# Six feature banks used as three pairs, with the exponential and the clamp over 128x1024

**Profiler page.** The page is one execution under the profiler, slowest core; times in us unless marked ns, Lnnn a source line. Parts: engine busy times, 40 slices in busy tenths (PEclk is TensorE's granted clock), DMA queues, the critical chain, the costliest instruction groups (busy, mean ns, idle before and its releaser), DMA issues.

```text
span 335.4 us, 6772 instructions
## 1 busy us (share of the span) xinstructions
PE 318.4 (95%) x1994; PEld 220.8 (66%) x1994; DVE 275.7 (82%) x547; ACT 227.4 (68%) x409; POOL 110.0 (33%) x117
## 2 busy tenths in 40 slices
PE   5987999999999999999899999999999999999995
PEld 2543455554655657677677777777777777787774
DVE  4798989998999897669779887888778888878884
ACT  1556988889889885766566766666666666666660
POOL 7672134263362463127472211131201213111220
PEclk9599999999999998799999999999999999999999
DMA  7634142443433300021210211221122212013011
GB/s 211 184 91 98 30 118 71 119 89 110 107 88 108 108 0 2 0 64 35 63 33 33 66 31 59 70 48 46 34 62 63 64 33 59 35 32 93 31 63 31
DMA packets 18997, 22.51 MB, mean 67 GB/s; under 512 B 2976, under 2 KB 13728, under 8 KB 18880
## 3 DMA queue, kind: packets, MB, share of 16 engines
q1 hardware_dynamic: 18976, 22.26, 24.0%
HBM read 14.84 MB, written 1.11 MB: 48 GB/s over the span
## 4 chain that ended last, share of the span: by engine, by line
PE 87%; DVE 4%; ACT 4%; issue 2%; DMA 1%; SPq 0%; ACTq 0%
PE feat_ps L974 27%; PE mix_ps L992 14%; PE x_ps L992 13%; PE feat_ps L857 7%; PE kv_ps L870 6%; PE at_ps L877 6%; PE feat_ps L861 4%; PE mix_ps L901 2%; PE feat_ps L826 2%; DVE proj_st L494 2%; ACT exps L733 1%; PE mix_ps L887 1%; DMA x_all<-x 1%; PE kv_ps L960 1%; PE kv_ps L999 1%
## 5 line engine op out<-in xcount | busy, mean ns | idle before, releaser
L780 ACT ACTIVATE feats<-feat_ps,b_s 128x512 f32<-128x512 f32 x128 | 88.1, 688 | 66.0 <-PE feat_ps L974 64.6
L540 DVE SCALAR_TENSOR_TENSOR feats<-exps,feat_ps 128x512 f32<-128x512 f32 x128 | 84.5, 680 | 9.3 <-ACT exps L733 6.1
L733 ACT ACTIVATE exps<-feat_ps 128x512 f32<-128x512 f32 x128 | 74.7, 612 | 15.7 <-PE feat_ps L861 8.5
L447 POOL TENSOR_TENSOR feats<-feats 128x512 f32<-128x512 f32 x26 | 33.8, 1299 | 128.3 <-DVE feats L669 128.3
L650 DVE CAST qk_hi<-feats 128x512 fp32r<-128x512 f32 x64 | 44.4, 694 | 28.7 <-ACT feats L780 28.6
L974 PE MATMUL feat_ps<-qk_hi,w_hi 128*128 128x512 f32 (+1 forms) x128 | 52.2, 408 | 0.0
L974 PE MATMUL feat_ps<-qk_lo,w_hi 128*128 128x512 f32 (+1 forms) x128 | 50.9, 398 | 0.0
L974 PE MATMUL feat_ps<-qk_hi,w_lo 128*128 128x512 f32 (+1 forms) x128 | 50.8, 397 | 0.0
L652 DVE TENSOR_TENSOR qk_lo<-feats,qk_hi 128x512 fp32r<-128x512 f32 x64 | 44.9, 702 | 2.8
L655 DVE TENSOR_TENSOR qk_lo<-feats,qk_hi 128x512 fp32r<-128x512 f32 x64 | 43.9, 686 | 0.0
L794 ACT CAST qk_hi<-feats 128x512 fp32r<-128x512 f32 x64 | 39.1, 611 | 0.0
(11 more groups left out here) (114 smaller groups left out, 454.8 us busy)
## 6 DMA issues: line engine op xcount, KB each, us to landing
exps<-gates_dram SPq DMA_DIRECT2D x32, 256.0 KB, 3.1
w_raw<-wcat SPq DMA_DIRECT2D x8, 512.0 KB, 3.6
stack<-qk_hi SPq DMA_DIRECT2D x64, 64.0 KB, 2.0
stack<-qk_lo SPq DMA_DIRECT2D x32, 64.0 KB, 2.1
out<-res SPq DMA_DIRECT2D x4, 256.0 KB, 3.6
feats<-proj SPq DMA_DIRECT2D x1, 768.0 KB, 8.3
x_all<-x SPq DMA_DIRECT2D x2, 256.0 KB, 3.3
x_all<-x SPq DMA_DIRECT2D x1, 512.0 KB, 6.0
```

What stands on the lines that cost most here:

```text
L540: dve.scalar_tensor_tensor(out=feats[:, u % FR, :], in0=exps[:, u % RING, :], scalar=1.0, in1=feat_ps[:, u % RING, :], op0=ALU.min, op1=AL ...
L733: act.activation(exps[:, u % RING, :], feat_ps[:, u % RING, :], ACT.Exp, bias=-1.0).then_inc(exp_done, 1)
L780: act.activation(gel[:, c, :], feat_ps[:, c, :], ACT.Gelu_apprx_tanh, bias=b1_s[:, e, c:c + 1]).then_inc(gelu_done, 1)
```

**Old kernel.**

| | before |
|---|---|
| median of 3 runs | 341.41 us (337.46 to 348.14) |
| span of the profiled execution | 335.4 us |
| PE, PEld busy | 318.4 us (95%), 220.8 us (66%) |
| DVE, ACT, POOL busy | 275.7 us (82%), 227.4 us (68%), 110.0 us (33%) |
| granted TensorE clock, mean | 0.980 |

**Reference program.**

```python
x = x + attn(layernorm(x)); x = x + ffn(layernorm(x))

# attn
q, k, v = split(x @ W_qkv.T)                     # heads: b h n 8
q_p = elu(einsum('bhnd,hdf->bhnf', q, proj)) + 1
k_p = elu(einsum('bhnd,hdf->bhnf', k, proj)) + 1
kv = einsum('bhnf,bhnd->bhfd', k_p, v)
attn = einsum('bhnf,bhfd->bhnd', q_p, kv)
z = 1 / (einsum('bhnf,bhf->bhn', q_p, k_p.sum(axis=2)) + 1e-8)
return (attn * z) @ W_out.T + b_out

# ffn
topk_w, topk_idx = top_k(softmax(x @ w_router), 2)
h = gelu(einsum('te,ieh->tih', x, w1) + b1)
out = einsum('tih,ihe->tie', h, w2) + b2         # summed with the top-2 weights
```

**Modification.** Six PSUM banks and six `exps` tiles form three pairs, and twelve `feats` tiles replace eight. The exponential and the clamp run once for two units. Key-value sums, their transposes and attention sums share one bank, `sum_ps`; the rounds run in groups of four key-value rounds and two attention rounds. The copy of the experts' high part moves from ScalarE to GpSimd. The loops over the batches are written out, the semaphore increments between waits go, and the expert stage finds its banks among the six. Two small tiles move into `exps`.

```diff
-RING = 4
-FR = 8
+RING = 6
+FR = 12
...
-        xnT = exps[:, 0:2, :]
+        xnT = exps[:, 4:6, :]
...
-        gate_T = sb("gate_T", [E, 2, GT])
-        res = sb("res", [P, TG, D])
+        gate_T = exps[0:E, 3:5, :]
+        res = exps[:, 2, :].rearrange("p (t d) -> p t d", d=D)
...
-        kv_ps = ps("kv_ps", [P, 512])
-        at_ps = ps("at_ps", [P, 512])
+        sum_ps = ps("sum_ps", [P, 512])
         mix_ps = ps("mix_ps", [P, 512])
-        x_ps = ps("x_ps", [P, 512])
+        aux_ps = feat_ps[:, 2, :]
+        x_ps = feat_ps[:, 1, :]
+        hid_at = (3, 4, 5, 0)
...
+        def used_by(n):
+
+            u = n % U
+            return n // U * U + (u + 1 if u < 8 else 8 + (u - 8) // 2 * 2 + 2)
...
+            def split_of(e):
+                k = e % 2
+                pool.wait_ge(w_in[k], e // 2 * 16 + 16)
+                pool.tensor_copy(w_hi[:, :, e, :], w_raw[:, k, :, :]).then_inc(whi_done, 1)
+                pool.wait_ge(whi_done, e + 1)
+                pool.tensor_tensor(w_lo[:, :, e, :], w_raw[:, k, :, :], w_hi[:, :, e, :].bitcast(F32),
+                                   ALU.subtract).then_inc(wlo_done, 1)
+
...
-            def body(b, k, r, units, tail, norm):
+            for b in range(B):
                 for u in range(U):
-
-                    dve.wait_ge(exp_done, b * U + (u + 1))
-                    if not (isinstance(b, int) and b * U + u < FR):
-                        dve.wait_ge(feat_used, b * U + (u + 1 - FR))
-
-                    dve.scalar_tensor_tensor(out=feats[:, u % FR, :], in0=exps[:, u % RING, :], scalar=1.0,
-                                             in1=feat_ps[:, u % RING, :], op0=ALU.min, op1=ALU.max
-                                             ).then_inc(feat_done, 1)
-                    if norm and u == 0:
-                        l2_stats_of(b - 2, k)
-                    if norm and u == 1:
+                    n = b * U + u
+                    if u % 2 == 0:
+                        dve.wait_ge(exp_done, n + 2)
+                        if n >= FR:
+                            dve.wait_ge(feat_used, used_by(n + 1 - FR))
+                        at, to = n % RING, n % FR
+                        dve.scalar_tensor_tensor(out=feats[:, to:to + 2, :], in0=exps[:, at:at + 2, :], scalar=1.0,
+                                                 in1=feat_ps[:, at:at + 2, :], op0=ALU.min, op1=ALU.max
+                                                 ).then_inc(feat_done, 2)
+                    if b >= 2 and u == 0:
                         l2_mv_of(b - 2)
-                    if tail and u == 6:
+                    if b >= 1 and u == 4:
                         den_of(b - 1)
-                    if tail and u == 7:
+                    if b >= 1 and u == 5:
                         rden_of(b - 1)
-                    if tail and u == 8:
+                    if b >= 1 and u == 6:
                         attn_of(b - 1)
-                    if tail and u == 15:
-                        if isinstance(b, int):
+                    if b >= 1 and u == 14:
+                        if b == 1:
                             dve.wait_ge(xb_done, 1)
-                        x1_of(b - 1, 1 - k)
-
-            batches(dve, body)
-
-            l2_stats_of(B - 2, 0)
+                        x1_of(b - 1, 1 - b % 2)
+                    if b >= 1 and u == 15:
+                        l2_stats_of(b - 1, 1 - b % 2)
...
+            def kvT_of(b):
+                act.wait_ge(feat_used, b * U + 8)
+                act.copy(kvT[:], sum_ps[:, 0:2 * F]).then_inc(kvT_sb, 1)
+
+            def kvz_of(b):
+                act.wait_ge(kvz_ps, b + 1)
+                src = sum_ps[:, 2 * F:4 * F].rearrange("p (s h l c) -> p l s h c", s=2, h=HG, l=2)
+                dst = kv_z[:].rearrange("p (s l h) c -> p l s h c", s=2, l=2)
+                for l in range(2):
+                    cp = act.copy(dst[:, l, :, :, SLOT * l:SLOT * l + SLOT], src[:, l])
+                cp.then_inc(kvz_sb, 1)
+
+            act.wait_ge(pool_set, 4)
+            for b in range(B):
                 for u in range(U):
-                    if units:
-                        act.wait_ge(feat_mm, b * U + (u + 1))
-                        act.activation(exps[:, u % RING, :], feat_ps[:, u % RING, :], ACT.Exp,
-                                       bias=-1.0).then_inc(exp_done, 1)
-                    if is_first(b) and u == 1:
+                    n = b * U + u
+                    if u % 2 == 0:
+                        at = n % RING
+                        act.wait_ge(feat_mm, n + 2)
+                        act.activation(exps[:, at:at + 2, :], feat_ps[:, at:at + 2, :], ACT.Exp,
+                                       bias=-1.0).then_inc(exp_done, 2)
+                    if b == 0 and u == 1:
                         v_of(CH - 1)
-                    if tail and u == 5:
+                    if b >= 1 and u == 5:
                         atT_of(b - 1)
-                    if norm and u == 10:
-                        xn2T_of(b - 2)
-                    if units and u in (2, 3):
-
-                        w = u - 2
-                        act.wait_ge(w_in[k], r * 16 + 16)
-                        act.copy(w_hi[:, w, b, :], w_raw[:, k, w, :]).then_inc(whi_done, 1)
-                    if units and u == 11:
-                        act.wait_ge(feat_used, b * U + 8)
-                        act.copy(kvT[:], kv_ps[:, 0:2 * F]).then_inc(kvT_sb, 1)
-                    if tail and u == 12:
-                        attnT_of(b - 1)
-                    if units and u == 13:
-                        act.wait_ge(kvz_ps, b + 1)
-                        src = kv_ps[:, 2 * F:4 * F].rearrange("p (s h l c) -> p l s h c", s=2, h=HG, l=2)
-                        dst = kv_z[:].rearrange("p (s l h) c -> p l s h c", s=2, l=2)
-                        for l in range(2):
-                            cp = act.copy(dst[:, l, :, :, SLOT * l:SLOT * l + SLOT], src[:, l])
-                        cp.then_inc(kvz_sb, 1)
-
-            act.wait_ge(pool_set, 4)
-            batches(act, body)
+                    if u == 13:
+                        if b >= 1:
+                            attnT_of(b - 1, mix_ps)
+                        kvT_of(b)
+                        if b >= 2:
+                            xn2T_of(b - 2, sum_ps)
+                    if u == 15:
+                        kvz_of(b)
...
-            def feature(k, u):
-                bank = u % RING
+            def feature(b, u):
+                n, k = b * U + u, b % 2
+                bank = n % RING
+                if n >= RING and u % 2 == 0:
+                    pe.wait_ge(feat_done, n - RING + 2)
...
+            def kv_rounds(b, us):
+
+                pe.wait_ge(feat_done, b * U + us[-1] + 1)
+                for u in us:
+                    g, j = u // 2, u % 2
+                    at = (b * U + u) % FR
+                    for h in range(HG):
+                        mm = pe.matmul(sum_ps[32 * h:32 * h + 32, (g // 2) * F:(g // 2 + 1) * F],
+                                       v_z[:, b % 2, j, HG * g + h, :], feats[:, at, h * F:(h + 1) * F],
+                                       start=(g % 2 == 0 and j == 0), stop=(g % 2 == 1 and j == 1))
+                    mm.then_inc(feat_used, 1)
+
+            def attn_rounds(b, gs):
+
+                pe.wait_ge(feat_done, b * U + 8 + 2 * gs[-1] + 2)
+                for g in gs:
+                    at = [(b * U + 8 + 2 * g + i) % FR for i in range(2)]
+                    for h in range(HG):
+                        mm = pe.matmul(sum_ps[32 * h:32 * h + 32, (g // 2) * N:(g // 2 + 1) * N],
+                                       kv_z[:, HG * g + h, :], feats[:, at[h // 2], (h % 2) * N:(h % 2 + 1) * N],
+                                       start=(g % 2 == 0), stop=(g % 2 == 1))
+                    mm.then_inc(feat_used, 2)
+
+            def kvz_of(b):
+                pe.wait_ge(kvT_sb, b + 1)
+                for s in range(2):
+                    mm = pe.transpose(sum_ps[:, (2 + s) * F:(3 + s) * F], kvT[:, s * F:(s + 1) * F], ident_s[:])
+                mm.then_inc(kvz_ps, 1)
...
-            def body(b, k, r, units, tail, norm):
-                if not is_first(b):
+            for b in range(B):
+                if b:
+                    k, r = b % 2, b // 2
                     pe.wait_ge(stack_in[k], r * (12 * 16) + 12 * 16 * k)
-                for u in range(U):
-                    if is_first(b) and u == 2:
-                        pe.wait_ge(lo_done, CH)
-                    if is_first(b) and u < 8 and u % 2 == 0:
-                        pe.wait_ge(stack_first[u // 2], 3 * 16)
-                    if units:
-                        if not (isinstance(b, int) and b * U + u < RING):
-                            pe.wait_ge(feat_done, b * U + (u + 1 - RING))
-                        feature(k, u)
-                    if is_first(b) and u == 0:
+                for q in range(U // 2):
```

(66 more changed lines are left out.)

**After the run.** Run time went down by 3.1%.

The changed kernel takes 327.82 us (median of 4 runs, 327.28 to 329.3); beside it the kernel before took 339.91 us (median of 4, 337.46 to 348.14). The ratio is 0.9691 with a 95% interval of 0.9628 to 0.9754: faster by 3.1%. Executions with a lower granted clock, as the one at 348.14 us, are left out of every ratio but not out of the medians, so 327.82 / 339.91 is not the ratio. The profiled spans went from 335.4 to 324.6 us.

A forecast was written before the change was run, and what follows sets the result against it. VectorE was taken to set the rate, TensorE close behind. Ten us saved by clamps, less 4 for waiting, less 1 to fill the first pair, plus 1 for fewer switches, made some 6 us: 335 us, range 328 to 344.

The forecast's parts named there:

- VectorE sets the rate, with TensorE close behind: Batch loop before the change: VectorE, busy 16.25 of 18.00 us (90%), was taken as the limit, TensorE nearly so.
- The chain of waits: Profile of the kernel before: drawn through TensorE, with short gaps, its feature matmuls waiting for VectorE to return a bank.
- The wide clamp and exponential: Elementwise work per pair: clamp 1222 instead of 1378 ns, exponential 1012 instead of 1224 ns; clamps save 1.25 us a batch.
- The saving of 0.156 us a pair: VectorE's clamp: one over 1024 columns instead of two over 512 saves 0.156 us, eight times a batch.
- the ten of the sum: Clamp saving over eight batches: 1.25 us each, ten us in all, before losses are taken off.
- Fewer switches return about 1 us: TensorE's short rounds: grouping them means fewer switches between them, returning about 1 us in the whole kernel.
- 4 less: Waiting from three circulating pairs and the end-of-batch chain: 0.45 us a batch given back, nearly 4 us in all.
- a tight chain over the shared bank: End of a batch: sums and transposes in one bank force TensorE, ScalarE, TensorE, ScalarE, TensorE in series; within the 0.45 us.
- ScalarE no limit: Copy of w_hi moved from ScalarE to GpSimd: ScalarE was not the limit; no gain was priced for it.
- The expert stage stayed as it was: Expert stage behind the batches: TensorE-bound, forecast to stay as it is.

**Why the prediction was wrong.**

The changed kernel took 327.82 us where 335 us was forecast, with a range of 328 to 344, and 0.9691 of the kernel before, where the forecast amounts to 0.981. The direction was right, the size and above all the cause were not. Below, a batch is the steady interval between two of VectorE's residual adds in the middle of the kernel, 12.97 us before and 11.29 us after. A round is a group of four TensorE matmuls, each into 32 columns of the array, that sums over the clamped features, and a block is one or more rounds in a row.

The main cause: the changed kernel runs its rounds in 4 blocks a batch where there were 11. Each block costs TensorE 0.35 us for the change between the full width of the array and its 32-column tiles and back. That was shown in bare matmuls that waited for nothing: alternating, a full-width feature matmul and a round took 0.78 us, grouped 0.43. With the rounds taken apart again in the changed kernel, into 9 blocks, a batch rose from 11.29 to 12.86 us and the time to 1.0065 of before. With only the key-value rounds put in fours in the kernel before, a batch fell from 12.97 to 12.01 us.

- "VectorE sets the rate, with TensorE close behind" is the step that failed. It rested on VectorE's 90% busy share and on feature matmuls that seemed to wait for VectorE. TensorE set the rate, with the changes of tiling in it. With exponentials and clamps cut back to 128x512, the changed kernel still does a batch in 11.30 us, VectorE 99.4% busy, with the 16 clamps that the kernel before had in 12.97 us. In the kernel before VectorE was kept waiting for the rest. The chain of waits, which lay on TensorE, was right.
- The wide clamp and exponential, 10 us in the forecast, brought nothing in the changed kernel (11.29 against 11.30 us a batch). The clamp's width is worth 0.10 to 0.25 us a batch there, and the exponential's costs 0.09 to 0.24. The saving of 0.156 us a pair came from the mean durations of single instructions; in a row a narrow clamp takes 0.644 and a wide one 1.187 us, 0.10 us less a pair. The even batches did fall by 10.1 us in all, near the ten of the sum. That is luck, since the gain came from the blocks.
- "Fewer switches return about 1 us", in the whole kernel, is the mis-sized term. Five of the seven saved blocks, put back in the changed kernel, cost 1.57 us in every batch (12.86 against 11.29), 9.4 us over the six even ones.
- "4 less", for three pairs that circulate and for a tight chain over the shared bank, took 0.45 us a batch to be lost in waiting. VectorE's idle time fell instead, from 1.13 to 0.36 us a batch. The six banks carried the blocks: with TensorE held to four units ahead, and narrow instructions, a batch took 12.78 us instead of 11.30. The chain is real: TensorE waits up to 0.9 us a batch for ScalarE's copy of the attention sums. There the forecast was wrong to call ScalarE no limit: with the copy of the experts' high part back on ScalarE, a batch took 0.52 us more. In the kernel before, with its key-value rounds in fours, the same move was worth nothing.
- The expert stage stayed as it was, as said: 190.7 and 190.8 us.

What stays open: of the 0.7 us between the kernel before with key-value rounds in fours (12.01 us) and the changed kernel, how much the attention rounds in twos, the six banks, the twelve feature tiles and the new order on VectorE bring each. They were not tried alone, nor was the shared bank, nor wide instructions in the kernel before. The 1.6 us saved ahead of the first residual add and the 0.8 us lost in the last interval were not explained either.

**What to carry to other kernels.**

Before pricing a change on the busiest elementwise engine, look at whether TensorE alternates between full-width matmuls and column-tiled ones, and count the alternations: each there-and-back cost 0.35 us here, more than the 0.21 us of a key-value round's own work. The profile does not name this cost. In the bare alternating matmuls TensorE is shown as busy for all of 6.29 us. Group such work in blocks, and check that the ring of banks still feeds the elementwise engines across a block: here six banks did where four took 1.48 us a batch more, while another order of rounds lived with four. Take the saving of a wider instruction from runs of them back to back, not from isolated durations.

**What the hardware showed that was not expected.**

The change between the 128-column and the 32-column use of the array costs 0.34 to 0.35 us for there and back, whether the full-width neighbours are fp32r (0.78 against 0.43 us a pair) or fp32 (0.98 against 0.64). Full-width fp32r and fp32 matmuls alternate for 0.02 us at most (0.67 against 0.65 us a pair). In the profile's weight loads it appears as "issue" gaps: 0.24 us before a round and 0.20 us after it, beside feature matmuls. The same 0.20 us may carry another engine's name when a semaphore happens to fall near it: of two such gaps in the kernel before, one is put down to VectorE.
